# DLRM tower: ten tables looked up by matmul instead of eight, selections made four or five chunks at a time, products in halves

### Which function is being tuned?

```python
e = stack([tbl_f[ids[:, f]] for f in range(26)], axis=1)          # 2048 x 26 x 128
v = concatenate([dense[:, None, :], e], axis=1)                   # 2048 x 27 x 128
g = einsum('bnd,bmd->bnm', v, v)[:, triu_rows, triu_cols]         # 351 products of pairs
h = concatenate([dense, g, dense], axis=1)                        # 2048 x 607
h = maximum(h @ W_top1 + b_top1, 0)                               # 512
h = maximum(h @ W_top2 + b_top2, 0)                               # 256
y = h @ W_top3                                                    # 2048 x 1
```

### Which lines change?

Ten tables stay in SBUF: six of 1,000 rows and four of 1,250, in pairs of equal size; 16 are gathered. A turn has 176 look-up matmuls instead of 132, and 32 gathers instead of 36. A selection is now made for four or five chunks of one table by a `tensor_tensor` that compares the ids, repeated for each chunk, with row numbers that stand in PSUM and are repeated over the samples. The ring holds three such selections. A pair of a turn takes four of them, so a turn takes 20 instructions of 1,024 or 1,280 elements where it took 34 of 512 (two of them 256).

The gram of a tile is issued in two halves of 128 matmuls with a part of layer 1 or layer 2 between them, except in the first turn. Layer 1 works in one PSUM bank of two blocks, its bias comes in as a row of the weights, and ReLU and rounding are one ACT instruction. The dense input is given transposed. ACT alone keeps the gathered vectors, except for the last tile. Rows of a table stand in SBUF so that each partition reads one run of memory; each table has a landing buffer of its own.

```diff
-N_MATRIX = 8
+N_MATRIX = 10
...
-    smallest = sorted(range(len(sizes)), key=lambda f: (sizes[f], f))[:N_MATRIX]
-    return [f for f in range(len(sizes)) if f not in smallest] + smallest
+    by_size = {}
+    for f in range(len(sizes)):
+        by_size.setdefault(sizes[f], []).append(f)
+    matrix = []
+    for size in sorted(by_size):
+        same = by_size[size]
+        matrix += same[:len(same) // 2 * 2]
+    matrix = matrix[:N_MATRIX]
+    return [f for f in range(len(sizes)) if f not in matrix] + matrix
...
-    SELECT_RING = 8
...
+    KINDS = sorted(set(CV))
+    SELECT_RING = 3
+    IDS_RING = 3
+    HALF = Q // 2
...
         vec_ps = [pb(f"vec_ps{i}", [P, 512]) for i in range(3)]
         gram_ps = pb("gram_ps", [P, Q * PITCH])
...
-        h1_ps = pb("h1_ps", [P, C1, UB])
+        h1_ps = pb("h1_ps", [P, 2, UB])
+        row_ps = pb("row_ps", [P, 512])
...
+            def table_to_low(m):
+                source = matrix_tables[m].rearrange("(k c) d -> k c d", k=KV)
...
-                if tile >= RING:
-                    pool.wait_ge(vec_made, (tile - RING + 1) * NG)
                 for g in range(NG):
+                    if tile >= RING:
+                        pool.wait_ge(vec_made, (tile - RING) * NG + g + 1)
                     for v in groups[g]:
-                        if v > 0:
-                            at = tile * NGT + v - 1
...
-            def look_up(turn, group, first):
...
+            def look_up(turn, group):
+                wait_bank(pe, turn, ("M", group))
+                if turn == 0:
                     pe.wait_ge(hi_ready, 2 * group + 2)
                     pe.wait_ge(lo_ready, 2 * group + 2)
-                out = vec_ps[bank_of(("M", group))]
-                for c in range(STEPS[group]):
-                    step = step_of(turn, group, c)
-                    if c % AT_ONCE == 0:
-                        pe.wait_ge(selected, step + AT_ONCE)
-                    mine = [m for m in (2 * group, 2 * group + 1) if c < CV[m]]
-                    for m in mine:
-                        half = out[:, (m % 2) * UB:(m % 2 + 1) * UB]
-                        chosen = select[:, step % SELECT_RING, m % 2, :]
-                        nc.tensor.matmul(half, table_hi[m][:, c, :], chosen, start=c == 0 and m == mine[0], stop=False,
+                out = vec_ps[bank_of(turn, ("M", group))]
+                for i in range(2):
+                    m = 2 * group + i
+                    half = out[:, i * UB:(i + 1) * UB]
+                    for c in range(STEPS[group]):
+                        part, at = divmod(c, STEPS[group] // 2)
+                        n = made_by(turn, group, i, part)
+                        if at == 0:
+                            pe.wait_ge(selected, n + 1)
+                        chosen = select[:, n % SELECT_RING, at, :]
+                        nc.tensor.matmul(half, table_hi[m][:, c, :], chosen, start=c == 0 and i == 0, stop=False,
                                          skip_group_check=True)
-                        last = nc.tensor.matmul(half, table_lo[m][:, c, :], chosen, start=False, stop=c == CV[m] - 1,
-                                                skip_group_check=True)
...
+            def tile_gram(turn, u, half):
+                if half == 0:
+                    wait_kept(pe, turn, u * NG + NG - 1)
+                    pe.wait_ge(dense_kept, turn + 1)
+                    pe.wait_ge(looked_kept, (turn + 1) * MG)
+                    if turn or u:
+                        pe.wait_ge(gram_kept, turn * U + u)
+                for j in range(half * HALF, (half + 1) * HALF):
                     for q in range(NQ):
-                        mine = vecs[u][:, q * Q + j, :]
+                        mine = vecs[:, u, q * Q + j, :]
                         last = nc.tensor.matmul(gram_ps[q * Q:q * Q + NV, j * PITCH:j * PITCH + NV], mine, mine,
...
-            def tile_pairs(turn, tile, first, last_turn=False):
...
+            for turn in range(1, TURNS - 1):
+                look_ups(turn)
+                tile_vectors(turn, 0)
+                tile_gram(turn, 0, 0)
+                layer1_dense(turn - 1, 0)
+                layer1_pairs(turn - 1, 0)
+                tile_gram(turn, 0, 1)
+                layer1_dense(turn - 1, 1)
+                layer1_pairs(turn - 1, 1)
+                tile_vectors(turn, 1)
+                tile_gram(turn, 1, 0)
+                layer2(turn - 1)
+                tile_gram(turn, 1, 1)
+                tile_pairs(turn, ("X", 0), turn * U)
+                layer3(turn - 1)
...
             def keep_vectors(turn, u):
                 for g in range(NG):
                     k = u * NG + g
-                    bank = vec_ps[bank_of(("T", k))]
-                    if not by_act(k):
+                    if dve_keeps(turn, k):
                         continue
-                    act.wait_ge(vec_made, turn * (U * NG) + (u * NG + g + 1))
+                    act.wait_ge(vec_made, turn * T_PER_TURN + k + 1)
                     n = len(groups[g])
-                    nc.scalar.copy(vecs[u][:, :, g * G4:g * G4 + n],
...
+            def relu1(turn, bank):
...
-                        nc.scalar.copy(h1_hi[:, o - 1:o + 1, :], h1_t[:, o - 1:o + 1, :]).then_inc(h1_high, 1)
...
-            def make_selection(turn, group):
-                if group == 0:
-                    dve.wait_ge(early_in, (turn + 1) * 32)
-                if group == EARLY:
-                    dve.wait_ge(late_in, (turn + 1) * 32)
-                ids, at = (ids_early, 2 * group) if group < EARLY else (ids_late, 2 * (group - EARLY))
-                for c in range(STEPS[group]):
-                    step = step_of(turn, group, c)
-                    if c % AT_ONCE == 0 and step + AT_ONCE > SELECT_RING:
-                        dve.wait_ge(select_used, step + AT_ONCE - SELECT_RING)
-                    both = [m for m in (0, 1) if c < CV[2 * group + m]]
-                    part = slice(both[0], both[-1] + 1)
-                    nc.vector.tensor_scalar(select[:, step % SELECT_RING, part, :],
-                                            ids[:, at + both[0]:at + both[-1] + 1, :], row_nof[:, c:c + 1],
-                                            None, ALU.is_equal).then_inc(selected, 1)
-            def lower_pairs(turn, u):
-                dve.wait_ge(pairs_high, turn * U + (u + 1))
-                nc.vector.tensor_tensor(pairs_lo[:, :, TILE[u]], pair_ps[0:KP, 0:NC * P].rearrange("p (c b) -> p c b", b=P),
-                                        pairs_hi[:, :, TILE[u]].bitcast(fp32), ALU.subtract).then_inc(pairs_low, 1)
-            def lower_dense(turn, u):
-                dve.wait_ge(dense_high, turn * U + (u + 1))
-                nc.vector.tensor_tensor(dense_lo[:, TILE[u]], vecs[u][:, :, 0], dense_hi[:, TILE[u]].bitcast(fp32),
+            def make_selection(turn, group, first=0, end=4):
+                n = turn * MG + group
+                dve.wait_ge(ids_in[n % IDS_RING], (n // IDS_RING + 1) * 32)
+                half = STEPS[group] // 2
+                for i, part in ((0, 0), (0, 1), (1, 0), (1, 1))[first:end]:
+                    k = made_by(turn, group, i, part)
+                    if k >= SELECT_RING:
+                        dve.wait_ge(select_used, k + 1 - SELECT_RING)
+                    numbers = numbers_of(KINDS.index(STEPS[group]), part * half, half).broadcast_to([KV, half, UB])
+                    nc.vector.tensor_tensor(select[:, k % SELECT_RING, 0:half, :],
+                                            ids[n % IDS_RING][:, i:i + 1, :].broadcast_to([KV, half, UB]),
+                                            numbers, ALU.is_equal).then_inc(selected, 1)
+            def lower_pairs(turn, user, tile):
+                dve.wait_ge(pairs_high, tile + 1)
+                part = TILE[tile % U]
+                nc.vector.tensor_tensor(pairs_lo[0:KP, :, part],
+                                        vec_ps[bank_of(turn, user)][0:KP, 0:NC * P].rearrange("p (c b) -> p c b", b=P),
+                                        pairs_hi[0:KP, :, part].bitcast(fp32), ALU.subtract).then_inc(pairs_low, 1)
...
+            def lower_h1(turn, bank):
+                two = slice(2 * bank, 2 * bank + 2)
+                dve.wait_ge(h1_high, turn * BANKS1 + bank + 1)
+                nc.vector.scalar_tensor_tensor(h1_lo[:, two, :], h1_ps[:, :, :], 0.0, h1_hi[:, two, :].bitcast(fp32),
+                                               ALU.max, ALU.subtract).then_inc(h1_low, 1)
...
+            def make_selections(turn):
+                make_selection(turn, 0, SELECT_RING)
+                for group in range(1, MG):
+                    make_selection(turn, group)
+                    if group == 2 and turn > 0:
+                        lower_pairs(turn, ("XB", 1), turn * U - 1)
...
+            for turn in range(1, TURNS - 1):
+                make_selections(turn)
+                make_selection(turn + 1, 0, 0, SELECT_RING)
```

(180 more changed lines are left out.)

472 lines of the change are left out of this document (197 added, 275 removed).

### Where does the old version spend its time?

The page is one execution under the profiler, slowest core; times in us unless marked ns, Lnnn a source line. Parts: engine busy times, 40 slices in busy tenths (PEclk is TensorE's granted clock), DMA queues, the critical chain, the costliest instruction groups (busy, mean ns, idle before and its releaser), DMA issues.

```text
span 419.0 us, 13535 instructions
## 1 busy us (share of the span) xinstructions
PE 324.0 (77%) x6112; PEld 301.4 (72%) x6112; DVE 218.8 (52%) x422; ACT 108.4 (26%) x220; POOL 297.7 (71%) x295
## 2 busy tenths in 40 slices
PE   0080387799889988998896888968789986998776
PEld 0080376699769976997796867957689875997675
DVE  0462646694549454945494085715476373933221
ACT  1121342113331333133312321123302420133303
POOL 6777877777778777777787777777777777777000
PEclk9997597699999999999999899989989989998959
DMA  7999953226322522383237222331226512122000
GB/s 79 234 133 210 233 127 102 60 62 114 85 60 62 110 84 59 63 107 85 60 66 118 70 59 53 102 107 51 66 51 106 103 47 60 45 55 55 9 2 0
DMA packets 29790, 35.14 MB, mean 84 GB/s; under 512 B 5573, under 2 KB 24519, under 8 KB 29734
## 3 DMA queue, kind: packets, MB, share of 16 engines
q1 hardware_dynamic: 20502, 15.39, 21.3%
q0 software_dynamic: 9216, 18.89, 17.5%
q10 hardware_dynamic: 16, 0.01, 0.0%
HBM read 34.26 MB, written 0.01 MB: 82 GB/s over the span
## 4 chain that ended last, share of the span: by engine, by line
POOL 45%; PE 30%; issue 18%; DMA 5%; ACT 2%; DVE 0%; ACTq 0%
POOL rows L322 45%; PE gram_ps L380 5%; PE h_ps L399 4%; PE vec_ps L346 4%; PE vec_ps L348 4%; DMA rows<-tbl,index 4%; PE h_ps L400 4%; PE h_ps L401 4%; PE vec_ps L364 3%; PE h_ps L448 1%; PE vec_ps L391 1%; DMA index<-ids_gather 1%; ACT vecs L524 0%; ACT vecs L508 0%; ACT staged L541 0%
## 5 line engine op out<-in xcount | busy, mean ns | idle before, releaser
L322 POOL DMA_INDIRECT rows<-tbl,index x288 | 296.9, 1031 | 89.1 <-issue 86.9
L346 PE MATMUL vec_ps<-select,table_hi 125*128 125x256 f32 x528 | 135.9, 296 | 41.6 <-DVE table_lo L606 23.0
L346 PEld LDWEIGHTS vec_ps<-select,table_hi 125*128 125x128 f32 x528 | 106.6, 202 | 43.3 <-issue 26.6
L348 PE MATMUL vec_ps<-select,table_lo 125*128 125x256 f32 x528 | 133.9, 292 | 1.1 <-issue 1.1
L348 PEld LDWEIGHTS vec_ps<-select,table_lo 125*128 125x128 f32 x528 | 106.6, 202 | 0.0
L380 PE MATMUL gram_ps<-vecs 128*27 128x27 f32 x4096 | 55.2, 196 | 28.9 <-issue 25.1
L380 PEld LDWEIGHTS gram_ps<-vecs 128*27 128x27 f32 x4096 | 46.1, 106 | 38.9 <-issue 33.8
L622 DVE TENSOR_SCALAR select<-ids_late,row_nof 125x512 fp32r<-125x512 int32 x144 | 62.7, 492 | 5.9 <-PE vec_ps L348 4.4
L508 ACT COPY vecs<-vec_ps 128x256 f32<-128x256 f32 x64 | 26.0, 487 | 142.8 <-PE vec_ps L348 142.8
L622 DVE TENSOR_SCALAR select<-ids_early,row_nof 125x512 fp32r<-125x512 int32 x128 | 53.7, 488 | 14.0 <-DMA ids_early<-ids_matrix 10.9
L364 PE MATMUL vec_ps<-ident,rows 128*128 128x128 f32 x304 | 43.7, 289 | 14.9 <-DMA rows<-tbl,index 7.1
(11 more groups left out here) (47 smaller groups left out, 301.6 us busy)
## 6 DMA issues: line engine op xcount, KB each, us to landing
rows<-tbl,index POOLq DMA_INDIRECT x288
ids_early<-ids_matrix SPq DMA_DIRECT2D x8, 480.0 KB
ids_late<-ids_matrix SPq DMA_DIRECT2D x8, 480.0 KB
staged<-tbl SPq DMA_DIRECT2D x4, 480.0 KB
rows<-tbl SPq DMA_DIRECT2D x3, 480.0 KB
rows<-dense SPq DMA_DIRECT2D x16, 64.0 KB
gram_b<-w_pairs SPq DMA_DIRECT2D x1, 702.0 KB
staged<-tbl SPq DMA_DIRECT2D x1, 600.0 KB
```

The lines of the kernel that those rows point to most:

```text
L322: nc.gpsimd.indirect_dma_start(out=rows[r][:, v * D:(v + 1) * D], out_offset=None, in_=gather_tables[v - 1][:, :], in_offset=bass.Indirect ...
L346: nc.tensor.matmul(half, table_hi[m][:, c, :], chosen, start=c == 0 and m == mine[0], stop=False, skip_group_check=True)
L348: last = nc.tensor.matmul(half, table_lo[m][:, c, :], chosen, start=False, stop=c == CV[m] - 1, skip_group_check=True)
```

### What were the times without the change?

| | before |
|---|---|
| median of 3 runs | 421.11 us (416.36 to 425.92) |
| the profiled execution's own time | 421.22 us |
| its span in the trace | 419.0 us |
| PE matmuls busy | 324.0 us, 77% |
| GpSimd busy | 297.7 us, 71% |
| DVE busy | 218.8 us, 52% |
| ACT busy | 108.4 us, 26% |
| mean granted clock of TensorE | 0.927 |

### What was expected?

GpSimd's gathers, with PE close, were taken to limit the old turn of 46.5 us; DVE's selections would pace the new look-ups. A 49 us turn adds 17 us over seven turns, start and end return 11: 421 + 17 - 11 = 427 us, 408 to 442.

### What happened to the run time?

New time over old: 1.081, so slower.

The changed kernel takes 453.28 us (median of 4 runs, 451.2 to 458.12), the kernel before 422.81 us beside it. The ratio is 1.081, with a 95% interval of 1.063 to 1.098. The profiled execution took 454.56 us, its span is 452.8 us.

The account below looks back on a forecast made before the run.

Parts of the forecast that it names:

- look-ups would be paced by DVE: Look-up stage of a turn: DVE's selections take 25 us and PE uses them in 21, so look-ups take 24.5 us instead of 16.
- twelve selections at 1.22 us and eight at 1.4: DVE's selections in a turn: twelve of 1,024 elements and eight of 1,280 come to 25 us, against 14 before.
- a turn at 49 us: Whole turn: 49 us against 46.5 before, plus 2.5 us in each of seven turns, or 17 us.
- GpSimd would stop setting the pace: Gathers of a turn: with four fewer, GpSimd needs about 43 us instead of 48 and no longer limits the turn.
- the way to the other side: Look-ups: DVE keeps up, PE's 21 us set them; turn about 46 us, kernel 406 us. Faster by over 2%: chance 0.22.
- gains at start and end: Outside the turns: start gives back perhaps 8 us (longer memory runs, no landing-buffer reuse), end 3 (one ReLU pass, layer 1 in between).
- the turn of the kernel before: Baseline turn: 46.5 us, with GpSimd's 36 gathers at 48 us and PE's own work nearly as long.
- 2.7 us a turn for putting other matmuls between the halves of each gram: Gram matmuls: most of PE's idle time without a releaser, about 1.3 us a gram, should go; minus 2.7 us a turn.
- about 3 us a turn for vanished waits for gathers and fewer transposes: PE in a turn: vanished gather waits and transposes give back about 3 us more; six fewer transposes counted as 0.7 us.

### Why was the prediction wrong?

**The outcome and its cause.** The kernel became 8% slower (453.3 against 422.8 us). The main cause is the work of DVE in the look-ups. There DVE needs 1.13 us for a selection of four chunks and 1.40 us for one of five, and PE uses them up in 0.96 and 1.2 us. DVE also picks products as the look-ups start, and only three selections are made ahead. So a turn's look-ups took 24.7 us, at DVE's pace, where PE's own work is 21.1. With the one-chunk selections of before put back alone the kernel took 428.7 us, and with the same wide instruction cut to two chunks 428.4 us. That is 25 us of the loss. The remainder, about 9 us against the kernel before (419.4 us beside those runs), is the net price of two more tables on PE with fewer gathers: with cheap selections, going from eight to ten tables cost 8 to 11 us (418.1 to 428.7 us).

**What was right.** The prediction named this cause. It held that look-ups would be paced by DVE and take 24.5 us a turn; they took 24.7. Its working for them is loose: twelve selections at 1.22 us and eight at 1.4 add up to 25.8 us and not to the 25 it gives; at the measured steps they come to 24.8. It put a turn at 49 us; it was 50.0. It held that GpSimd would stop setting the pace; it then waited 52.6 us for PE. And it named DVE keeping up as the way to the other side, with a turn of about 46 us and a kernel of 406 us. Where DVE did keep up, the turn was 45.8 to 47.1 us, but the kernel took 428.4 to 428.7 us, because that sum counted from the same baseline and with the same gains at start and end, and these failed.

**The step that failed: what the new turn was set against, and the gains at both ends.** The sum was 421 us, plus 2.5 us in each of seven turns, less 11 us at the start and the end. A turn grew by 4.6 us and not by 2.5: 32.4 us in seven turns and not 17. The start and the end gave back nothing and cost 1.4 us together. These two errors, 15 and 12 us, are of like size and make up the miss.

**The turn before.** The prediction took 46.5 us as the turn of the kernel before, from one turn. Its seven turns took 43.4, 41.9, 41.1, 46.8, 48.2, 49.1 and 47.0 us, 45.4 on average; the one taken was the first of the disturbed ones, with a wait of 3.7 us for a gather. That is 8 us of the miss, and the turn of 50.0 in place of 49 is 7 us more. Against the three undisturbed turns the change added 7.4 to 8.0 us each, close to the 8.4 us of longer look-ups (24.7 against 16.3). Against the four others, in which gathers, stalls and a lower clock had cost PE time, it added only 0.4 to 4.2 us.

**The start and the end.** The prediction gave 8 us back at the start and 3 at the end. The start was the same (82.7 against 82.5 us) and the end 1.2 us longer. A gain at the start does exist: with eight tables in the new form the start was 69.1 us. The two extra tables and their selections took it all. Within that, DVE stood 14.5 us waiting for ids that were queued behind the tables and the weights; issued ahead of the weights, they shortened the start by 5.5 us. Which part of the new form gives the gain, and why the end did not become shorter, no run shows.

**The halves of a gram.** The prediction gave 2.7 us a turn for putting other matmuls between the halves of each gram, two grams a turn. The stalls that this was to remove fell from 25.1 to 7.4 us, 2.2 us a turn, and with the halves side by side 1.3 us of stall a gram came back, so the term was right within 0.5 us. What it left out is a new wait: before each gram PE waited 0.9 us for ACT (14.3 us, 16 times), which alone now keeps the gathered vectors: 1.8 us a turn. It is larger than the 1 us by which a turn was longer than forecast; that it is the reason is not shown, since no run removed it alone.

**GpSimd.** The prediction gave back about 3 us a turn for vanished waits for gathers and fewer transposes. Taking four gathers out of a turn did free GpSimd: it waited 52.6 us for PE, where before it waited 0.6 us. The waits for gathers that the trace of the kernel before names are only 7.1 us. But its last four turns took 47.8 us on average, at GpSimd's pace of 47 to 48.5 us for 36 gathers, against 42.1 us in the first three: at most 23 us in all could come back there (an estimate from the turns; gathers, stalls without a releaser and a lower clock are not separated in it). The look-ups took 8.4 us more in each of seven turns, 59 us. 59 less 23 is 36 us, against 32.4 measured; with cheap selections 4.8 us more in each, 34 less 23 is 11, against 12. With eight tables in the new form the kernel took 419.1 us, and with cheap selections as well 418.1 us, so nothing but the two tables and their selections carries the loss.

**The sum with what was measured.** 421 + 32.4 for the turns + 0.2 for the start + 1.2 for the end = 455 us, against 453.3.

### What carries over to other kernels?

Where one engine feeds another in a loop, compare the two steps for the same amount of work (here 1.13 us against 0.96) and what else the feeding engine does in that stage, and not their busy shares: DVE was busy 62% of the span and still set the pace of half of each turn. Turns of one kernel can differ by 8 us (here 41.1 to 49.1); read the length of every turn before one is taken as the baseline. An engine that never waits, as GpSimd before the change, sets the turn once its lead is used up, though the waits named for it are few. And count gains at the start only after adding what the change itself puts there.

### What did the runs show of the hardware?

The way in which DVE makes the selections changes what a gather costs GpSimd. In two kernels that differ in the selections and their ring alone, a gather took 1,057 ns beside `tensor_scalar` selections from SBUF and 967 ns beside `tensor_tensor` with one operand in PSUM; with eight tables 1,015 and 959 ns. It is the kind and not the length: beside `tensor_tensor` selections cut to two chunks a gather took 971 ns. The Trainium skill, page "SBUF — State Buffer", section "SBUF: two separate sides", says that DVE in a two-port mode, or with two SBUF inputs against a GpSimd instruction that reads SBUF, locks GpSimd out of a pair of ports that they share, and that GpSimd cannot write the descriptors of its transfers meanwhile. The numbers agree with that, but neither trace shows the port itself. The gain of 90 ns over 256 gathers, 23 us of GpSimd's time, was worth nothing with ten tables: GpSimd had slack there.

A run of 256 small gram matmuls has a stall of about 1.3 us that nothing in the profile releases, and it is mostly absent when 128 of them stand between other matmuls (7.4 us in all, against 22.9 with the halves side by side and 25.1 before). What the stall is was not found.
